# Scattering edge records by 128 rows instead of 125, and the matrix products of the placement step in another order

## The edit

The record tensor gets 128 spare rows behind its end. Slots and records are now given to the transfer on all 128 partitions; the three partitions that hold no edges have fixed slots, different ones for each, in the spare rows, and send zeros that are set at the start. TensorE's step is cut into pieces with semaphores of their own: the key products are issued first and wait only for the ranks of the step before, and not for its base update; the flips of the sources come after the network's first two pieces and wait for the base update, since they share banks with the lookup.

```diff
+SPILL = GRID + (NOV + 1) * P
...
-    REC = nc.dram_tensor("edge_records", (GRID + (NOV + 1) * P, RW), F32)
+    REC = nc.dram_tensor("edge_records", (SPILL + P, RW), F32)
...
-            rec_out = rec_space[0:EP, :].rearrange("p (r s j w) -> p r s j w", r=4, s=NS, j=2)
+            rec_rings = rec_space[:, :].rearrange("p (r s j w) -> p r s j w", r=4, s=NS, j=2)
+            rec_out = rec_rings[0:EP]
...
-            slot_i = sb(st, "slot_i", [EP, 4, NS], I32)
+            slot_all = sb(st, "slot_all", [P, 4, NS], I32)
+            slot_i = slot_all[0:EP, :, :]
...
+                    v(lambda e: e.memset(rec_space[:, NB * FW:4 * NS * 2 * RW], 0.0)),
+                    po(lambda e: e.iota(slot_all[:, :, :].rearrange("p r s -> p (r s)"), pattern=[[1, 4 * NS]], base=SPILL - EP * 4 * NS,
+                                        channel_multiplier=4 * NS)),
...
                 if name == "tensor":
-                    for i in range(ITER):
-                        e.wait_ge(s_hot, i + 1)
+                    def compare_keys(i):
                         e.wait_ge(s_rank, i)
-                        e.wait_ge(s_dve, i)
                         for s in range(NS):
                             o, col = at4(s, EP), s * SC + i
                             e.matmul(keyT[0:EP, o:o + EP], bs_16[:, col:col + 1].broadcast_to([EP, EP]), ident_64[:, :], start=True, stop=False)
-                            e.matmul(keyT[0:EP, o:o + EP], bd_16[:, col:col + 1].broadcast_to([EP, EP]), ident_16[:, :], start=False, stop=True)
+                            last = e.matmul(keyT[0:EP, o:o + EP], bd_16[:, col:col + 1].broadcast_to([EP, EP]), ident_16[:, :], start=False, stop=True)
+                        last.then_inc(s_keys, 1)
+
+                    def flip_sources(i):
+                        e.wait_ge(s_hot, i + 1)
+                        e.wait_ge(s_dve, i)
                         for s in range(NS):
                             o = at4(s, EP)
                             last = e.matmul(bsT[0:NB, o:o + EP], one_bs[:, i % 2, s, :], ident_16[:, :], start=True, stop=True)
-                        last.then_inc(s_pe, 1)
-                        mlp_step(i + LEAD, "flip", READY)
-                        mlp_step(i + LEAD - 1, "hide", READY)
-                        mlp_step(i + LEAD - 2, "multiply", READY)
+                        last.then_inc(s_flat, 1)
+
+                    def count_step(i):
...
+                    def find_bases(i):
                         e.wait_ge(s_bst, i + 1)
                         for s in range(NS):
                             o = at4(s, 2 * NB)
                             last = e.matmul(found_ps[0:EP, o:o + 2 * NB], one_bsT[:, s, :], base[:, s, :, :].rearrange("p a b -> p (a b)"), start=True, stop=True)
-                        last.then_inc(s_pe, 1)
+                        last.then_inc(s_found, 1)
+
+                    for i in range(ITER):
+                        compare_keys(i)
+                        mlp_step(i + LEAD, "flip", READY)
+                        mlp_step(i + LEAD - 1, "hide", READY)
+                        flip_sources(i)
+                        mlp_step(i + LEAD - 2, "multiply", READY)
+                        count_step(i)
+                        find_bases(i)
...
                 if name == "scalar":
                     for i in range(ITER):
-                        e.wait_ge(s_pe, 2 * i + 1)
+                        e.wait_ge(s_flat, i + 1)
...
                 if name == "vector":
                     for i in range(ITER):
-                        e.wait_ge(s_pe, 2 * i + 1)
+                        e.wait_ge(s_keys, i + 1)
...
-                        e.wait_ge(s_pe, 2 * i + 2)
+                        e.wait_ge(s_found, i + 1)
...
-                            e.indirect_dma_start(REC[:, :], bass.IndirectOffsetOnAxis(ap=slot_i[:, i % 4, s:s + 1], axis=0),
-                                                 rec_out[:, (i // 2) % 4, s, i % 2, :], None).then_inc(s_scat[i % 4], 16)
+                            e.indirect_dma_start(REC[:, :], bass.IndirectOffsetOnAxis(ap=slot_all[:, i % 4, s:s + 1], axis=0),
+                                                 rec_rings[:, (i // 2) % 4, s, i % 2, :], None).then_inc(s_scat[i % 4], 16)
```

More of the change, by code:

```diff
@@ L65, in build @@
         order, turn, absorb = sem("order"), sem("turn"), sem("absorb")
-        s_load, s_pe, s_dve, s_rank, s_idx = (sem(n) for n in
-            ("prep_load", "prep_pe", "prep_dve", "rank_done", "slots_done"))
+        s_load, s_dve, s_rank, s_idx = (sem(n) for n in ("prep_load", "prep_dve", "rank_done", "slots_done"))
         s_asm, s_gated = sem("records_assembled"), sem("records_gated")
@@ L70, in build @@
         s_gap, s_low = sem("place_low_gaps"), sem("place_low_hots")
+        s_keys, s_flat, s_found = sem("place_keys_compared"), sem("place_sources_flipped"), sem("place_bases_found")
         m_flip, m_in, m_hid, m_act, m_out = (sem("mlp_" + n) for n in ("flipped", "taken", "hidden", "activated", "multiplied"))
```

## The computation

```python
gate = silu(edge_attr @ F1W + F1b) @ F2W + F2b
gate = gate + (emb[atom_z[src]] * (emb[atom_z[dst]] @ adapt)).sum(-1, keepdims=True)
msg = gate * h[dst] * (cw * mj)[:, None]
agg = segment_sum(msg, src, N)
...
for i in range(4):                       # attention layers
    score = (q[src] * k[dst]).sum(-1) + 0.1 * (edge_attr * q[src][:, :40]).sum(-1) + logm[dst]
    ...                                  # softmax over the edges of one source
    h = ln(h + leaky(concat(h, aggi) @ Wu[i]))
...
for _ in range(5):                       # spreading steps
    h = 0.2 * segment_sum(w[:, None] * h[row], col, n) + 0.8 * x
```

## The kernel as it stood

| | |
|---|---|
| time, median of 3 (lowest to highest) | 9344.96 us (9342.37 to 9352.58) |
| span of the profiled execution | 9492.4 us |
| first to last record transfer of the stage | 457.8 to 2945.5 us of the span |
| busy over the whole span | PE 80%, VectorE 65%, ScalarE 59%, GpSimd 62% |
| busy from 1000 to 2000 us | PE 66%, VectorE 59%, ScalarE 49%, GpSimd 77% |
| granted TensorE clock from 1000 to 2000 us | 0.76 to 0.77 of full speed |
| share of the 16 DMA engines from 1000 to 2000 us | 0.19 |

### Its profile

One profiled execution on the slowest core, in us unless ns is written; L12 is line 12 of the kernel. 1 busy time (PEld: TensorE's weight loads), 2 busy tenths in 40 slices (PEclk: granted clock), 3 DMA queues, 4 the chain that ended last, 5 costly groups with the idle time before them and its releaser, 6 DMA issues. The chain is left out here.

```text
span 9492.4 us, 369062 instructions
## 1 busy us (share of the span) xinstructions
PE 7608.9 (80%) x153756; PEld 7157.8 (75%) x153756; DVE 6156.3 (65%) x16052; ACT 5594.3 (59%) x16290; POOL 5855.0 (62%) x7876
## 2 busy tenths in 40 slices
PE   3466666666666888888699988998799979997999
PEld 3455555555556888888589987998799969996998
DVE  3455555556556777878777767776777777774111
ACT  0144454445445888888577866887688857782000
POOL 0177777777776555555478866887588858881000
PEclk9977777777778999999799989998899979997999
DMA  9311121121114666666366636764467636663655
GB/s 379 149 38 47 42 48 43 42 48 43 45 40 127 214 207 209 215 208 212 106 221 219 224 124 198 227 222 159 160 221 224 202 125 221 220 226 146 251 243 215
DMA packets 741670, 1544.86 MB, mean 163 GB/s; under 512 B 151436, under 2 KB 454932, under 8 KB 735515
## 3 DMA queue, kind: packets, MB, share of 16 engines
q1 hardware_dynamic: 629373, 1438.50, 44.9%
q0 software_dynamic: 103968, 77.87, 4.0%
q10 hardware_dynamic: 6654, 4.72, 0.2%
HBM read 1101.49 MB, written 417.51 MB: 160 GB/s over the span
## 5 line engine op out<-in xcount | busy, mean ns | idle before, releaser
L832 POOL DMA_INDIRECT edge_records<-rec_space,slot_i x1600 | 1920.9, 1201 | 751.6 <-issue 654.4
L1802 ACT ACTIVATE vals<-carry_h,weight 128x49 f32<-128x49 f32 x9604 | 2321.3, 327 | 6.5
L1642 PE MATMUL psum<-TT,hd_t 128*128 128x97 bf16 x28812 | 1524.8, 209 | 150.2 <-DMA hs_t<-one_hots 105.6
L1642 PEld LDWEIGHTS psum<-TT,hd_t 128*128 128x128 fp8e4 x28812 | 1361.4, 98 | 169.4 <-issue 166.8
L1847 POOL TENSOR_TENSOR vals<-vals 128x343 f32<-128x343 f32 x1372 | 1062.5, 774 | 92.8
L1842 POOL TENSOR_TENSOR vals<-vals 128x343 f32<-128x343 f32 x1372 | 1045.6, 762 | 4.7 <-ACT vals L1802 4.7
L1645 PE MATMUL psum<-ts,hs_t 128*128 128x49 bf16 x28812 | 977.4, 185 | 28.6 <-issue 27.5
L1707 DVE SCALAR_TENSOR_TENSOR xks<-recs,psum 128x343 f32<-128x343 f32 x1372 | 696.6, 508 | 442.4 <-PE psum L1645 430.8
L737 PE MATMUL psum<-ident,bs 125*125 125x125 bf16 x1600 | 324.2, 292 | 819.3 <-DVE base L806 770.2
L737 PEld LDWEIGHTS psum<-ident,bs 125*125 125x125 bf16 x1600 | 294.4, 200 | 846.8 <-issue 846.8
L1679 PE MATMUL psum<-vals,hs 128*128 128x147 bf16 x9604 | 881.0, 235 | 44.8 <-POOL vals L1847 26.5
(11 more groups left out here) (339 smaller groups left out, 17611.3 us busy)
## 6 DMA issues: line engine op xcount, KB each, us to landing
AJ<-adjacency SPq DMA_DIRECT2D x35, 5488.0 KB, 16.9
recs<-attributes SPq DMA_DIRECT2D x196, 686.0 KB, 5.7
hs<-one_hots SPq DMA_DIRECT2D x392, 336.0 KB, 3.0
one_hots<-hots SPq DMA_DIRECT2D x343, 336.0 KB, 4.0
edge_records<-zeros SPq DMA_DIRECT2D x49, 2278.5 KB
recs_g<-edge_records SPq DMA_DIRECT2D x343, 325.5 KB, 5.0
recs<-attributes SPq DMA_DIRECT2D x196, 514.5 KB, 3.6
hd_t<-one_hots SPq DMA_DIRECT2D x196, 448.0 KB, 4.6
```

The lines of the kernel that those rows point to most:

```text
L832: e.indirect_dma_start(REC[:, :], bass.IndirectOffsetOnAxis(ap=slot_i[:, i % 4, s:s + 1], axis=0), rec_out[:, (i // 2) % 4, s, i % 2, :], ...
L1642: e.matmul(D(g, c), hd_t[:, p, g, c, :], TD[:, k, g * GC + c, :], start=k == 0, stop=k == 2)
L1802: last = e.activation(vals[:, c, 0, :], carry_h[:, par(back), c, :], ACT.Copy, scale=weight[:, par(back), c:c + 1])
```

## Measured

The edit saved 3.5% of the run time.

| | before | after |
|---|---|---|
| time, median (lowest to highest) | 9348.77 us (9342.37 to 9355.61, 4 runs) | 9020.76 us (8999.78 to 9028.04, 4 runs) |
| ratio, 95% interval | | 0.9646 (0.9632 to 0.9660) |
| span of the profiled execution | 9492.4 us; 9361.2 us when profiled once more | 9026.2 us |
| first to last record transfer | 2487.7 us; 2382.4 us when profiled once more | 2050.2 us |

The change takes 328 us off.

What follows compares the result with a forecast made beforehand. GpSimd's issue of 1600 indirect transfers was taken to bound the edge placement. Terms of -373 us for issue, +5 for clearing and about +20 for waits came near -350 us, giving 8995 us, range 8925 to 9225 us.

Steps and rivals of the forecast that it cites:

- GpSimd's issue bounds the stage: Placement of the edges: GpSimd's 1600 transfers at 1.48 us set a floor of 2368 us; slot waits only 97.3 us.
- 128 rows are issued in 0.23 us less than 125: Record transfers in the edge placement: scatters of 128 rows save 1600 x 0.233 = 373 us, judged from 947 ns set-up gathers.
- It goes by the number of rows: GpSimd's indirect transfers: the 0.23 us difference comes from 128 against 125 rows, not from gather against scatter.
- The strongest way to the other side: Scatter issue: three more rows cost 2.4% (46 us), TensorE's new order saves less; 9375 us, slower given 0.05.
- Between the two: Placement steps: pauses before the lookup hang on transfers landing late and hold the step near 11.5 us; about 9190 us.
- A step of some 9 us is within reach: TensorE's placement step: key products moved ahead leave the loop through base, flips, copy and lookup; 10.0 us is needed.
- The new order could give back at most 97 us of waits: TensorE's order in placement: alone returns at most 97.3 us of slot waits; beside faster issue, waits about that size stay.
- Some 20 us of new waits and 5 us for the clearing: Costs set against the saving: about 20 us for more waits, some 5 us for longer clearing in the set-up.

## Looking back

### Why the prediction was right

The cause of the gain is the issue time of the record transfers on GpSimd. With 125 rows GpSimd was busy 1.18 us for one and with 128 rows 0.97 us, it issues 1600 of them with 0.30 us between two, and nothing else sets the length of the placement stage: 1600 x (1.178 - 0.969) = 334 us by the medians, and the stage went from 2382 to 2050 us, the whole kernel from 9349 to 9021 us. With the rows changed and TensorE's order left alone the ratio to the kernel before was 0.9646 (0.9630 to 0.9663), just that of the full change; with the order changed and 125 rows kept it was 1.0008 (0.9997 to 1.0019).

Point by point:

- **GpSimd's issue bounds the stage.** Right, and more so than the first trace showed. In a second profile GpSimd did not wait for slots (all 1599 pauses between transfers are some 0.30 us), and VectorE waited 824 us for a place in the ring. The 97 us of waits and the pauses ahead of the lookup in the first trace belonged to that one execution, which spans 9492 us where the timed runs took 9349.
- **128 rows are issued in 0.23 us less than 125.** Right in kind, off in size by a tenth: 0.21 us, so that 373 us should have been 334. The reason given was good only by luck. It rested on gathers of 128 rows that took 947 ns; but these were measured while VectorE happened to stand still for 32.8 and 19.4 us. In the second profile of the same kernel they took 1203 ns, longer than a transfer of 125 rows, and read there they would have spoken for no gain at all. Held back until VectorE's one-hots were done, they took 944 ns again. During the placement few transfers are longer (mean 977 against median 969 ns), so the undisturbed gather was the fair comparison, but nothing in the prediction told the two cases apart.
- **It goes by the number of rows.** Right as against gather or scatter, and too vague: why three more rows should be cheaper was left open, and that 128 is a good number was luck. What counts is how many rows the fullest DMA engine gets when the rows are dealt evenly: 112, 120, 121 and 128 rows took 0.93 to 1.00 us, 125 took 1.18, 124 took 1.31 and 127 took 2.54 us, with a kernel of 12506 us. These are 7, 8, 11, 8, 25, 31 and 127 rows on the fullest engine, if the rows are spread over the largest divisor of their number up to 16. The Trainium skill, page "DMA: Bandwidth & Descriptors", section "Why a DMA increments its semaphore by 16 and not by 1", states that rule and names 127 partitions as a case of one engine; these times agree with it. The profile does not say which engine moved a packet, but the packet sizes fit this spread for every number of rows (125 rows go as five times 12 + 12 + 1 records). That the same spread also lengthens the issue on GpSimd is what the runs here add.
- **The strongest way to the other side, three more rows make the issue 2.4% longer.** It fell: 128 rows are cheaper than 125. (The term is 45 us, not 46.)
- **Between the two, pauses ahead of the lookup that hang on late landings, 9190 us.** It fell: profiled again, with 125 rows that land 3.1 us after their issue, the kernel shows no such pauses. The time did not follow from its own numbers either: 200 steps of 11.5 us are 2300 us, 189 us under the 2489 of the first profile and only 82 us under the 2382 of the second.
- **A step of some 9 us is within reach for TensorE and VectorE.** Right in direction, the size was off: with only half of the transfers issued the new order ran a step in 7.4 us and the old in 9.9 us. So the old order was itself just fast enough for 8 x 1.27 = 10.2 us, and this is why the new order is worth nothing here, though it takes 523 us off (8963 to 8440 us) once GpSimd has half the work. Part of that can be the granted clock of TensorE, 0.97 against 0.80 from 1000 to 2000 us.
- **The new order could give back at most 97 us of waits, and waits of about that size were expected to stay.** Measured: nothing given back and nothing left, since those waits are not there in other executions.
- **Some 20 us of new waits and 5 us for the clearing.** Both were too many. In the full change GpSimd never paused longer than 0.31 us between two transfers, so there were no new waits. The clearing is 0.40 us for 415 columns of the tile and the fixed slots 0.16 us, and the stage began at 401.0 us where it had begun at 400.5.

The two errors lean opposite ways: 40 us too much for the issue and some 24 us too much for the costs. The sum of 350 us therefore came closer to the measured 328 than its largest term did: the issue alone gave 334, and the 6 us that are missing are within what the rest of the kernel differs between profiles.

### What to carry to other kernels

Give an indirect transfer that GpSimd issues a number of partitions that divides among 16 engines or nearly so (120 and 121 rows were almost as cheap as 128), and pad with rows that go to spare places if the data has fewer: three dummies turned 5 x 25 rows into 16 x 8 and took 0.21 us off each issue. One row less than 128 made each issue 1.57 us longer, and with pauses that came on top the stage took 3.4 us a transfer instead of 1.28. Before a row of a trace is taken as a price, look at what the neighbouring engines did in that stretch, and profile once more when the span is above the timed runs; here one row read 947 or 1203 ns in two executions of one kernel. And a change that shortens a chain which is not the bound should be priced at nothing, but it can be measured by taking the bound away: half of the transfers showed 7.4 against 9.9 us a step. Look at the granted clock when doing so, since here it rose as well.

### What the runs showed of the hardware that I had not expected

- The time GpSimd needs to issue an indirect transfer is not set by the bytes or the rows alone: 64 rows took 897 ns and 128 rows 969 ns, so twice the rows cost 72 ns, while 127 rows took 2539 ns. From 25 to 127 rows on one engine it is (2539 - 1179) / 102 = 13.3 ns a row.
- By the packet sizes, DMA engines that get no rows of an indirect transfer are not left out: with 125 rows eleven of them got packets of 48 + 48 + 4 bytes each, 4 bytes for every one of the 25 rows that the five others had, and with 127 rows fifteen got 4 bytes for each of 127. With 120 and 128 rows, 8 on each engine, the issue is nearly the same (983 and 969 ns).
- The time from issue to landing goes the same way: 2.3 us with 128 rows, 3.1 us with 125 and 7.0 us with 127.
- Beside VectorE's instructions with two bf16 tiles from SBUF an indirect gather's issue was 0.26 us longer (1200 against 944 ns), and neither full DMA traffic nor TensorE's work alone did this (0.94 to 0.95 us). Not every gather that met such an instruction was longer. The Trainium skill, page "GPSIMD Engine Reference", section "Specifications", says that GpSimd shares its SBUF interfaces with VectorE, with contention where a VectorE instruction has two SBUF inputs or runs in a mode that takes both ports. The two instructions here have two SBUF inputs, so these numbers agree, apart from the overlaps that cost nothing; which of the two conditions acts was not tried.
- What made VectorE pause on something unnamed in the first profile of the kernel before (534 us in 112 times ahead of the lookup) stays open. It did not come back in the second profile, nor in that of the kernel with the old order and 128 rows.
